# Theta projections, first output and last scores spread between the other steps of an attention kernel, on four stage buffers instead of six

## The chip, the core and the metric

The kernel runs on one core of a Trainium2 chip. Five engines run their own instruction streams and meet at semaphores: TensorE (PE in the profile, with its weight loads as PEld), VectorE (DVE), ScalarE (ACT), GpSimd (POOL) and SyncE (SP), which here issues nearly all transfers. The metric is the device time of one execution in microseconds (us); lower is better.

## What is computed

The reference is a non-local block (dot-product attention over all pixels) on x of shape (2, 256, 80, 80), in float32. With n = 6400 pixels and 128 inner channels:

```python
g_x = _proj(x, g_w, g_b).reshape(b, CI, n).transpose(0, 2, 1)
theta_x = _proj(x, theta_w, theta_b).reshape(b, CI, n).transpose(0, 2, 1)
phi_x = _proj(x, phi_w, phi_b).reshape(b, CI, n)
f = jnp.einsum('bnc,bcm->bnm', theta_x, phi_x)
f_div_C = jax.nn.softmax(f, axis=1)
y = jnp.einsum('bnm,bmc->bnc', f_div_C, g_x)
return _proj(y.transpose(0, 2, 1).reshape(b, CI, h, w), W_w, W_b) + x
```

The softmax runs over axis 1, the pixels n, for each pixel m.

## The kernel before

**Tiles and steps.** The pixels m of an image are cut into 50 tiles of 128, so the two images give tiles T = 0 to 99 (LAST = 99). One tile's scores are a 128 x 6400 array, made in 7 steps of 1024 columns (the last has 256). A score step is three matmul products (phi_lo with theta_hi, phi_hi with theta_lo, phi_hi with theta_hi), since each operand is split into a rounded high part and a low remainder. A product step, probabilities times g, is three products in the same way and is added to `y_sum`.

**A period** is the work of one T: for each step j, TensorE makes score step j of tile T and then product step j of tile T-2. Ahead of step 4 it projects phi and g of tile T+1 (P below). VectorE evicts each score step, keeping its maximum, and adds each product step to `y_sum`; at the end of the period it reduces the maxima to `neg_max`. ScalarE then takes the exponential of the whole tile (`scores`, with its sum), rounds it to `probs_hi` in four chunks (steps 0; 1, 2; 3, 4; 5, 6; `round_hi`) and scales g. GpSimd subtracts to get `probs_lo`, chunk by chunk (`lo_part`). `probs_hi` and `probs_lo` exist once, so chunk k of tile T-1 waits until the product steps of tile T-2 that read it are done.

**Order.** Each engine's stream is written out by hand and runs in order; a wait holds everything behind it on that engine. Two double buffers in PSUM carry TensorE's results: `pair` (scores, projections, theta, output) and `y_pair` (products). The n-th use of `pair` waits until use n-2 is drained (`await_pair`).

**Theta and output.** Theta of an image is made in 8 strips of 800 columns (two halves of 400, from two `stage` buffers of 400 columns each); ScalarE writes `theta_hi` from a strip, VectorE then `theta_lo`, which drains it. The output of an image is 8 strips too: two 400-column halves for each of two channel blocks, which VectorE adds to x (the residual, loaded into the same stage buffers, 400 KB each) and SyncE stores. Before, all 8 theta strips of an image stand in one block ahead of its first tile. The output of image 0 stands in the period T = 52: a strip goes ahead of the step whose product would overwrite its part of `y_sum`. The output of image 1 follows the last products; four of its strips use a free scores tile ("spares").

There are six stage buffers. Loads for output strip j go out on SyncE's queue between stores: a load waits for the store that empties its buffer, and stands behind the wait for the strip that the next store belongs to.

**End.** GpSimd makes `probs_lo` of the last tile except for steps 0 and 1, which VectorE subtracts (`tail_lo_part`).

Of the kernel before, what the change touches and what calls it, by code (L numbers as in the profile page):

```python
# [5 lines left out]
def build_non_local_block(nc, x, g_wT, g_b, theta_wT, theta_b, phi_wT, phi_b, out_wT, out_b, out):  # L6
# [33 lines left out]
    USES = STEPS + 1  # L40
# [3 lines left out]
    STAGES = 6  # L44
# [6 lines left out]
    with ctx:  # L51
# [39 lines left out]

        halves = [pair[i][:, :].rearrange("p (h c) -> p h c", h=2)[:, :, 0:HALF] for i in range(2)]
# [11 lines left out]
        tile0_projected = sem("tile0_projected")  # L104
        tile0_taken = sem("tile0_taken")
# [47 lines left out]
        FIRST_PROJ = 4  # L153
        WEIGHTS = 6

        def output_in(T):

            known = isinstance(T, int) and T > TILES and T <= LAST
            return T // TILES - 1 if known and T % TILES == 2 else None

# [12 lines left out]
        VECTOR_STEPS = 2  # L173
        assert CHUNK_STEPS[0] == (0,) and CHUNK_STEPS[1] == (1, VECTOR_STEPS)

        def lo_chunks(U):

            last = isinstance(U, int) and U == LAST
            return [(k, max(steps[0], VECTOR_STEPS * last)) for k, steps in enumerate(CHUNK_STEPS) if k or not last]

        def lo_count(U, k):

            return U * CHUNKS + k + 1 - (isinstance(U, int) and U == LAST)
# [9 lines left out]
        def extra(T):  # L193
            return sum(STRIPS * (T >= b * TILES) + HB * STRIPS * (T > b * TILES + 2) for b in range(1, B))

        def period_base(T, e):

            return STRIPS + USES * T + e

        def theta_base(b):  # L200
            return period_base(b * TILES, extra(b * TILES - 1)) if b else 0

        def theta_use(b, j):
            return theta_base(b) + j

        def outputs_ahead(T, j):

            return 0 if output_in(T) is None else HB * strips_ahead(j)

        def projection(T, e):  # L210

            return period_base(T - 1, e) + PROJ_AT + outputs_ahead(T - 1, PROJ_AT - 1)

        def use(T, j, e):

            late = j >= PROJ_AT and runs(T)[3]
            return period_base(T, e) + j + late + outputs_ahead(T, j)

        def output_use(b, j, o):

            T = (b + 1) * TILES + 2
            if b < B - 1:
                ahead = next(i for i in range(STEPS) if strips_ahead(i) > j)
                return use(T, ahead, extra(T)) - HB * (strips_ahead(ahead) - j) + o

            return period_base(LAST + 1, extra(LAST)) - 1 + HB * j + o

        def buffer(par, idx):

            return (STRIPS + par * USES + idx) % 2  # L230

        def step_buffer(T, par, j):
            return buffer(par, j + (j >= PROJ_AT and runs(T)[3]))

        def schedule(period, theta):
            for b in range(B):
                theta(b)
                for T in range(b * TILES, (b + 1) * TILES):
                    period(T, T % 2, extra(T))
            for T in range(LAST + 1, LAST + 3):  # L240
                period(T, T % 2, extra(LAST))
# [37 lines left out]
        def _(sp):  # L279
            def load_tile(b, t, par):  # L280

                T = b * TILES + t
                if since(T, 2):

                    sp.wait_ge(phi_ready, T - 1)
                sp.dma_start(x_tile[par][:, :, :], xf[b, :, :, t * P:(t + 1) * P]).then_inc(x_tile_in[par], 16)
# [5 lines left out]
            def load_theta(b, i):  # L292
                u = theta_stage(b, i)
                if u >= STAGES:

                    n = u - STAGES
                    sp.wait_ge(pair_filled, theta_use(n // BLOCKS, n % BLOCKS // 2) + 1)
                load_stage(b, i, u)
# [5 lines left out]
            def load_residual(b, i):  # L304
# [4 lines left out]
                else:  # L309

                    sp.wait_ge(pair_filled, theta_use(B - 1, (BLOCKS + i - STAGES) // 2) + 1)
# [12 lines left out]
            def output(b):  # L324

                for i in range(BLOCKS - 2 * (b == B - 1)):
# [13 lines left out]
                    if b == B - 1 and STAGES <= i < STAGES + 2:  # L340

                        load_residual(b, i + 2 * SPARES)

            load_theta(0, 0)
            load_theta(0, 1)
            load_tile(0, 0, 0)
            load_tile(0, 1, 1)
            for i in range(2, BLOCKS):
                load_theta(0, i)
            for i in range(STAGES):  # L350
                load_theta(1, i)
            load_tile(0, 2, 0)
            load_tile(0, 3, 1)
            for t in range(4, TILES):
                load_tile(0, t, t % 2)

            for t in range(3):
                load_tile(1, t, t % 2)
            for i in range(STAGES, BLOCKS):
                load_theta(1, i)  # L360
            for i in range(STAGES):
                load_residual(0, i)
            for t in (3, 4):
                load_tile(1, t, t % 2)
            output(0)
            load_tile(1, 5, 1)
            for t in range(6, TILES):
                load_tile(1, t, t % 2)
# [17 lines left out]
        def _(pe):  # L386
# [14 lines left out]
            def project(T, par, into, signal):  # L401


                pe.wait_ge(x_tile_in[par], (T - par) * 8 + 16)
                for k in range(KC):
                    nc.tensor.matmul(into[:, 0:P], w_phi[:, k, :], x_tile[par][:, k, :],  # L406
# [342 lines left out]
```

## Time and profile before

| what | us |
|---|---|
| median of 3 runs (range) | 1914.62 (1913.8 to 1916.03) |
| the profiled execution: its time | 1913.66 |
| its span, first to last instruction | 1911.9 |
| TensorE busy | 1896.1 (99%) |
| VectorE, GpSimd, ScalarE busy | 1654.8, 1537.1, 1291.8 |

The span is 1.8 us shorter than the time of the same execution. TensorE is the engine that is busy all along. A busy TensorE is not one at its peak, because the ends of matmuls are modelled; so stretches are compared by the starts of groups in the chain of waits.

### The profile page before, as it was taken

Reading aid. Unit: us, or ns where it says so; the run is one execution under the profiler, and the core shown is the slowest. Engines: PE = TensorE matmul, PEld = TensorE weight load, DVE = VectorE, ACT = ScalarE, POOL = GpSimd, SP = SyncE. Lnnn points to the kernel's source line nnn. Section 1 sums busy time; section 2 is a strip of 40 time slices with the busy share of each in tenths; the row PEclk is TensorE's granted clock in tenths of the full one; section 3 lists DMA queues with packets and bytes.
Section 4 is the critical chain, followed back from the end, with each engine's and each line's share of the span. In section 5 each row is a group of like instructions: output and inputs, shape, how many; then the busy total and the mean of one; then the engine's idle time right before and its main releaser. Section 6 shows DMA issues by size and latency. Waiting matters only on the chain.

```text
span 1911.9 us, 23654 instructions
## 1 busy us (share of the span) xinstructions
PE 1896.1 (99%) x8856; PEld 1561.0 (82%) x8856; DVE 1654.8 (87%) x2550; ACT 1291.8 (68%) x918; POOL 1537.1 (80%) x603
## 2 busy tenths in 40 slices
PE   8999999999999999999999999999999999999998
PEld 5888888888888888888777888888888888888885
DVE  4888888888888888888688888888888888888887
ACT  2777777677677677677555767767767767767762
POOL 0888888888888888888466888888888888888883
PEclk9999999999999999999999999999999999999999
DMA  6000000000000000000443000000000000000106
GB/s 212 9 9 7 9 9 6 9 7 9 9 6 9 9 6 9 9 6 9 142 141 96 7 9 6 9 9 6 9 9 7 9 9 7 9 9 6 61 1 223
DMA packets 52784, 54.53 MB, mean 29 GB/s; under 512 B 3520, under 2 KB 50624, under 8 KB 52672
## 3 DMA queue, kind: packets, MB, share of 16 engines
q1 hardware_dynamic: 51136, 52.44, 8.6%
q8 instruction: 71, 1.16, 0.3%
q10 hardware_dynamic: 1536, 0.59, 0.1%
q14 instruction: 41, 0.34, 0.1%
HBM read 39.91 MB, written 13.11 MB: 28 GB/s over the span
## 4 chain that ended last, share of the span: by engine, by line
PE 97%; DMA 1%; DVE 1%; ACT 0%; SPq 0%; issue 0%; DVEq 0%
PE y_pair L397 44%; PE pair L397 44%; PE pair L480 2%; PE pair L409 2%; PE pair L406 2%; PE pair L422 2%; DMA out_dram<-stage 1%; ACT scores L533 0%; DVE scores L675 0%; DMA stage<-in_x_dram 0%; DMA w_theta<-in_theta_wT_dram 0%; DVE y_sum L687 0%; DVE stage L635 0%; DVE probs_lo L644 0%; DVE theta_lo L714 0%
## 5 line engine op out<-in xcount | busy, mean ns | idle before, releaser
L571 POOL TENSOR_TENSOR probs_lo<-scores,probs_hi 128x2048 fp32r<-128x2048 f32 (+2 forms) x399 | 1453.2, 3669 | 100.0 <-ACT probs_hi L508 100.0
L675 DVE TENSOR_SCALAR_CACHE_REDUCE scores<-pair 128x1024 f32<-128x1024 f32 (+1 forms) x700 | 776.4, 1109 | 125.1 <-PE pair L397 66.3
L508 ACT ACTIVATE probs_hi<-scores 128x2048 fp32r<-128x2048 f32 (+2 forms) x400 | 615.2, 1539 | 324.6 <-PE y_pair L397 321.5
L687 DVE TENSOR_TENSOR y_sum<-y_pair,y_sum 128x1024 f32<-128x1024 f32 (+1 forms) x686 | 761.2, 1110 | 79.8 <-PE y_pair L397 3.9
L533 ACT ACTIVATE scores<-scores,neg_max 128x6400 f32<-128x6400 f32 x100 | 565.9, 5659 | 4.1 <-DVE neg_max L698 4.1
L397 PE MATMUL pair<-theta_hi,phi_lo 128*128 128x512 f32 (+1 forms) x1300 | 409.5, 390 | 3.2 <-DVE scores L675 2.4
L397 PE MATMUL y_pair<-probs_hi,g_lo 128*128 128x512 f32 (+1 forms) x1300 | 400.9, 383 | 3.1 <-DVE y_sum L687 2.4
L397 PE MATMUL pair<-theta_lo,phi_hi 128*128 128x512 f32 (+1 forms) x1300 | 400.0, 383 | 0.0
L397 PE MATMUL y_pair<-probs_lo,g_hi 128*128 128x512 f32 (+1 forms) x1300 | 398.8, 382 | 0.0
L397 PE MATMUL y_pair<-probs_hi,g_hi 128*128 128x512 f32 (+1 forms) x1300 | 398.6, 382 | 0.0
L397 PE MATMUL pair<-theta_hi,phi_hi 128*128 128x512 f32 (+1 forms) x1300 | 398.3, 381 | 0.0
L397 PEld LDWEIGHTS y_pair<-probs_hi,g_lo 128*128 128x128 f32 x1300 | 244.0, 188 | 53.2 <-issue 3.2
L397 PEld LDWEIGHTS pair<-theta_lo,phi_hi 128*128 128x128 f32 x1300 | 244.0, 188 | 52.4
L397 PEld LDWEIGHTS pair<-theta_hi,phi_hi 128*128 128x128 f32 x1300 | 244.0, 188 | 49.2
L397 PEld LDWEIGHTS y_pair<-probs_lo,g_hi 128*128 128x128 f32 x1300 | 244.4, 188 | 48.0
L397 PEld LDWEIGHTS y_pair<-probs_hi,g_hi 128*128 128x128 f32 x1300 | 244.5, 188 | 47.9
L397 PEld LDWEIGHTS pair<-theta_hi,phi_lo 128*128 128x128 f32 x1300 | 230.1, 189 | 44.5 <-DVE scores L675 4.8
L577 POOL TENSOR_TENSOR phi_lo<-phi_full,phi_hi 128x128 fp32r<-128x128 f32 x100 | 45.8, 458 | 236.3 <-ACT phi_hi L511 236.3
L520 ACT ACTIVATE g_scaled<-g_full,inv_sum 128x128 f32<-128x128 f32 x100 | 40.5, 405 | 147.4 <-DVE inv_sum L650 147.4
L511 ACT ACTIVATE phi_hi<-phi_full 128x128 fp32r<-128x128 f32 x100 | 31.1, 311 | 73.2 <-DVE phi_full L614 73.2
L406 PEld LDWEIGHTS pair<-x_tile,w_phi 128*128 128x128 f32 x396 | 59.3, 190 | 8.7 <-DVE scores L675 0.4
L409 PE MATMUL pair<-w_g,x_tile 128*128 128x128 f32 x396 | 60.4, 275 | 0.0
(32 smaller groups left out, 596.3 us busy)
## 6 DMA issues: line engine op xcount, KB each, us to landing
stage<-in_x_dram SPq DMA_DIRECT2D x56, 400.0 KB, 4.2
x_tile<-in_x_dram SPq DMA_DIRECT2D x100, 128.0 KB, 2.2
out_dram<-stage SPq DMA_DIRECT2D x24, 400.0 KB, 3.9
scores<-in_x_dram SPq DMA_DIRECT2D x4, 800.0 KB, 5.3
out_dram<-scores SPq DMA_DIRECT2D x4, 800.0 KB, 4.0
w_theta<-in_theta_wT_dram ACTq DMA_DIRECT2D x1, 128.0 KB, 4.3
w_phi<-in_phi_wT_dram ACTq DMA_DIRECT2D x1, 128.0 KB, 5.7
w_g<-in_g_wT_dram ACTq DMA_DIRECT2D x1, 128.0 KB, 6.2
```

The costliest lines, as they stand in the source:

```text
L397: last = nc.tensor.matmul(into[:, at - start(j):at - start(j) + width], stationary[:, :], moving[:, at:at + width], start=i == 0, stop=i = ...
L406: nc.tensor.matmul(into[:, 0:P], w_phi[:, k, :], x_tile[par][:, k, :], start=k == 0, stop=k == KC - 1)
L409: last = nc.tensor.matmul(into[:, BANK:BANK + CI], x_tile[par][:, k, :], w_g[:, k, :], start=k == 0, stop=k == KC - 1)
L422: last = nc.tensor.matmul(halves[n % 2][:, h, :], w_out[:, o * P:(o + 1) * P], y_sum[:, at:at + HALF], start=True, stop=True)
L480: last = nc.tensor.matmul(halves[n % 2][:, h, :], w_theta[:, k, :], stage[:, u % STAGES, k, :], start=k == 0, stop=k == KC - 1)
L508: nc.scalar.activation(chunk(probs_hi, k), chunk(scores[q], k), ACT.Copy).then_inc(hi_ready, 1)
L520: nc.scalar.activation(g_scaled[:, :], g_full[q][:, :], ACT.Copy, scale=inv_sum[q][:, :])
L533: nc.scalar.activation(scores[q][:, :], scores[q][:, :], ACT.Exp, bias=neg_max[q][:, :], accum_out=row_sum[q][:, :]).then_inc(exp_done, 1)
L571: nc.gpsimd.tensor_tensor(probs_lo[:, columns], scores[q][:, columns], probs_hi[:, columns].bitcast(f32), ALU.subtract).then_inc(lo_ready, 1)
L577: nc.gpsimd.tensor_tensor(phi_lo[par][:, :], phi_full[:, :], phi_hi[par][:, :].bitcast(f32), ALU.subtract).then_inc(phi_ready, 1)
L675: nc.vector.tensor_scalar(columns_of(scores[par], j), pair[step_buffer(T, par, j)][:, 0:end(j) - start(j)], 0.0, None, ALU.add, ALU.max, a ...
L687: made = nc.vector.tensor_tensor(columns_of(y_sum, j), products_of, columns_of(y_sum, j), ALU.add)
```

## The change

1. **Four stage buffers** (`STAGES = 4`), for theta, for residuals and for stores.
2. **Head.** SyncE issues the weights in its own queue: `w_theta` first, then stage buffers 0 and 1, `w_phi`, `w_g`, buffers 2 and 3, the rest when buffers come free. TensorE first runs two matmuls on a memset tile (`WARM`). Theta strip 0 goes first, then the projections of tiles 0 and 1 (from stage buffer 0), then the other strips with the score steps of tile 0 between them as soon as their strips are there. These strips use `y_pair`, with semaphores of their own.
3. **Theta of image 1** stands in the period T = 49, two strips after each of the steps 3, 4, 5 and 6.
4. **Output of image 0** stands in the periods T = 51 (strips 0 to 3, after steps 1, 2, 4, 6) and T = 52 (strips 4 to 7, ahead of steps 1, 3, 4, 5).
5. **Last scores.** At T = 99 the score steps run two steps (`LEAD`) ahead of the products.
6. **End.** VectorE subtracts step 1 of the last tile alone, after all of tile 98's additions; GpSimd takes step 0. The reciprocal of the last sum stands ahead of product step 3 of tile 98, one step earlier.

```diff
-    STAGES = 6
+    WARM = (512, 384)
+    STAGES = 4
+        LEAD = 2
+        THETA_AFTER = {3: (0, 1), 4: (2, 3), 5: (4, 5), 6: (6, 7)}
+        OUTPUT_AFTER = {1: (0,), 2: (1,), 4: (2,), 6: (3,)}
+        OUTPUT_BEFORE = {1: (4,), 3: (5,), 4: (6,), 5: (7,)}
+        def walk(theta, project, score, products, output, close):
+            theta(0, 0)
+            project(0)
+            project(1)
+            step = 0
+            for j in range(1, STRIPS):
+                theta(0, j)
+                while strips_before_step(step) <= j:
+                    score(0, step)
+                    step += 1
...
+                ahead = LEAD if T == LAST else 0
+                for j in range(STEPS + ahead):
+                    if j == PROJ_AT and proj:
+                        project(T + 1)
...
+                    if multiplies and j >= ahead:
+                        products(T - 2, j - ahead)
+                    if T == TILES - 1:
+                        for i in THETA_AFTER.get(j, ()):
+                            theta(1, i)
+                    if T == TILES + 1:
+                        for i in OUTPUT_AFTER.get(j, ()):
+                            output(0, i)
...
-                if is_last(T + 1):
-                    tail_lo_part(1)
+                if T == LAST + 1:
+                    tail_lo_part(VECTOR_STEP)
```

**Where instructions move, 1: TensorE at theta of image 1.** `pair0` and `pair1` are the two buffers. Before, the period T = 49 ends with its short step 6, and the eight strips follow in one block:

```order
L397 MATMUL pair1<-theta_hi,phi_hi1 128x256
L397 MATMUL y_pair1<-probs_hi,g_lo1 128x256
L397 MATMUL y_pair1<-probs_lo,g_hi1 128x256
L397 MATMUL y_pair1<-probs_hi,g_hi1 128x256
L480 MATMUL pair0<-stage,w_theta 128x400 x4
L480 MATMUL pair1<-stage,w_theta 128x400 x4
```

Now, around step 4 of the same period:

```order
L421 MATMUL y_pair0<-probs_hi,g_hi1 128x512 x2
L508 MATMUL pair1<-stage,w_theta 128x400 x4
L508 MATMUL pair0<-stage,w_theta 128x400 x4
L439 MATMUL pair1<-x_tile0,w_phi 128x128 x2
L442 MATMUL pair1<-w_g,x_tile0 128x128 x2
L421 MATMUL pair0<-theta_hi,phi_lo1 128x512 x2
```

The score step that follows the projection writes the buffer that the strip just ahead of the projection filled.

**2: SyncE at the output of image 0.** Before:

```order
L333 DMA out_dram<-stage 128x2x400 [waits pair_drained]
L290 DMA stage<-in_x_dram 128x2x400 [waits stage_out5]
L333 DMA out_dram<-stage 128x2x400
L290 DMA stage<-in_x_dram 128x2x400 [waits stage_out0]
L333 DMA out_dram<-stage 128x2x400 [waits pair_drained]
```

Now:

```order
L358 DMA out_dram<-stage 128x2x400 [waits pair_drained]
L309 DMA stage<-in_x_dram 128x2x400 [waits stage_out3]
L358 DMA out_dram<-stage 128x2x400
L309 DMA stage<-in_x_dram 128x2x400 [waits stage_out0]
L305 DMA x_tile<-in_x_dram 128x2x128 [waits phi_ready]
```

The pattern is the same, but the load behind the first store of strip j (the one that waits for `pair_drained`) fetched the second half for strip j+2 before and fetches the second half for strip j+1 now.

**3: VectorE at the end.** The rows begin with the additions of tile 98. Before:

```order
L687 TENSOR_TENSOR y_sum<-y_pair,y_sum 128x1024 [waits y_filled] x4
L650 RECIPROCAL inv_sum<-row_sum 128x1 [waits exp_done]
L687 TENSOR_TENSOR y_sum<-y_pair,y_sum 128x1024 [waits y_filled]
L644 TENSOR_TENSOR probs_lo<-scores,probs_hi 128x1024 [waits hi_ready]
L687 TENSOR_TENSOR y_sum<-y_pair,y_sum 128x1024 [waits y_filled]
```

Now:

```order
L717 TENSOR_TENSOR y_sum<-y_pair,y_sum 128x1024 [waits y_filled] x3
L691 RECIPROCAL inv_sum<-row_sum 128x1 [waits exp_done]
L717 TENSOR_TENSOR y_sum<-y_pair,y_sum 128x1024 [waits y_filled] x3
L717 TENSOR_TENSOR y_sum<-y_pair,y_sum 128x256 [waits y_filled]
L685 TENSOR_TENSOR probs_lo<-scores,probs_hi 128x1024 [waits hi_ready]
```

The reciprocal, which waits for the last exponential, stands one addition earlier, and one subtraction is left, behind the additions.

## Rows read from the trace of the kernel before

**Rows 1.** The page's busy times, and a table by stretches (columns: first line).

```profile
PE 1896.1 (99%) x8856; PEld 1561.0 (82%) x8856; DVE 1654.8 (87%) x2550; ACT 1291.8 (68%) x918; POOL 1537.1 (80%) x603
...
0.00:10.00 10.00, 4.97 (x8) 2.66 (x9) 0.00 (x0) 1.49 (x2) 0.20 (x4) 1.00 0.77 231
```

**Rows 2.** Chain of waits at the start (start us, us, what).

```profile
0.74 4.25 DMA w_theta<-in_theta_wT_dram
...
5.03 13.99 PE pair L480 x32
...
43.60 5.74 ACT scores L533 x2
...
50.71 3.04 PE pair L397 x12
```

**Rows 3.** Timeline of weight loads, first theta strips (start us, us, engine, line).

```profile
6.53 0.34 PEld L480 LDWEIGHTS pair<-stage,w_theta 128*128 128x128 f32 x1 [0.33 <-issue]
...
10.53 0.34 PEld L480 LDWEIGHTS pair<-stage,w_theta 128*128 128x128 f32 x1 [0.33 <-issue]
...
13.27 5.11 PEld L480 LDWEIGHTS pair<-stage,w_theta 128*128 128x128 f32 x16 [0.26 <-issue]
```

**Rows 4.** Chain of waits between the images.

```profile
919.65 21.49 PE pair L480 x64
941.14 1.39 PE pair L397 x6
...
952.50 0.45 PE pair L409 x4
...
959.14 1.39 PE pair L397 x6
...
977.15 2.70 PE pair L422 x8
...
1018.42 1.39 PE pair L397 x6
```

**Rows 5.** Timeline, theta strip 0 of image 1: its eviction.

```profile
922.37 0.93 ACT L559 ACTIVATE theta_hi<-pair,bias_theta 128x800 fp32r<-128x800 f32 x1 [1.36 <-PE pair L480]
923.33 1.05 DVE L714 SCALAR_TENSOR_TENSOR theta_lo<-pair,bias_theta,theta_hi 128x800 fp32r<-128x800 f32 x1 [2.39 <-ACT theta_hi L559]
```

**Rows 6.** A store's issue; stage loads' median us to landing: image 1's theta, output.

```profile
989.47 0.37 SPq L333 DMA_DIRECT2D out_dram<-stage  x1
...
stage<-in_x_dram SPq DMA_DIRECT2D x16, 400.0 KB, 3.9
...
stage<-in_x_dram SPq DMA_DIRECT2D x7, 400.0 KB, 4.7
DMA to landing us min/median/max: 2.6/4.6/5.9
```

**Rows 7.** Timeline at the end (start us, us, engine, line).

```profile
1863.88 1.27 ACT L508 ACTIVATE probs_hi<-scores 128x1280 fp32r<-128x1280 f32 x1 [1.51 <-PE y_pair L397]
...
1865.12 5.66 ACT L533 ACTIVATE scores<-scores,neg_max 128x6400 f32<-128x6400 f32 x1
...
1870.89 1.06 ACT L508 ACTIVATE probs_hi<-scores 128x1024 fp32r<-128x1024 f32 x1
...
1874.44 10.78 POOL L571 TENSOR_TENSOR probs_lo<-scores,probs_hi 128x1024 fp32r<-128x1024 f32 x3 [1.34 <-ACT probs_hi L508]
...
1875.83 2.08 DVE L644 TENSOR_TENSOR probs_lo<-scores,probs_hi 128x1024 fp32r<-128x1024 f32 x1
...
1877.96 0.73 PE L397 MATMUL y_pair<-probs_hi,g_lo 128*128 128x512 f32 x2 [0.63 <-DVE probs_lo L644]
```

**Rows 8.** L571 at the end (ns min/median/max); mean ns over the whole run.

```profile
L571 POOL TENSOR_TENSOR probs_lo<-scores,probs_hi x3: 2389/2926/5548, 1874.4 to 1882.3; 128x1024 fp32r<-128x1024 f32 x1, 128x2048 fp32r<-128x2048 f32 x1, 128x1280 fp32r<-128x1280 f32 x1
...
L571 POOL TENSOR_TENSOR probs_lo<-scores,probs_hi 128x2048 fp32r<-128x2048 f32 x199 | 920.4, 4653 | 2.5 <-ACT probs_hi L508 2.5
...
L675 DVE TENSOR_SCALAR_CACHE_REDUCE scores<-pair 128x1024 f32<-128x1024 f32 x600 | 734.9, 1225 | 125.1 <-PE pair L397 66.3
```

More of the change, by code:

```diff
@@ L203, in theta_use @@
[L203 to L217, printed above, removed]
-        def output_use(b, j, o):
[L221 to L241, printed above, removed]
+        def strips_before_step(j):
+            return sum(i * STRIP < end(j) for i in range(STRIPS))
@@ new lines, in build_non_local_block, with number, theta_use @@
+        pair_use = {}
+        def number(*key):
+            pair_use[key] = len(pair_use)
+        walk(theta=lambda b, j: number("theta", b, j) if b else None,
+             project=lambda T: number("project", T),
+             score=lambda T, j: number("score", T, j),
+             products=lambda U, j: None,
+             output=lambda b, j: [number("output", b, j, o) for o in range(HB)],
+             close=lambda T: None)
+        def theta_use(j):
+            return pair_use["theta", 1, j]
@@ L243, in y_buffer, with projection, use @@
+        def projection(T):
+            return pair_use["project", T]
+        def use(T, j):
+            return pair_use["score", T, j]
+        def output_use(b, j, o):
+            return pair_use["output", b, j, o]
         def y_buffer(par, j):
@@ L485, in _, with score @@
-            schedule(period, theta)
+            def score(T, j):
+                par, n = T % 2, use(T, j)
+                await_pair(n)
+                if j == 0:
+                    pe.wait_ge(phi_ready, T + 1)
+                if T == 0:
+                    pe.wait_ge(theta_drained, strips_before_step(j))
+                if T == TILES:
+                    pe.wait_ge(pair_drained, theta_use((end(j) - 1) // STRIP) + 1)
+                parts = ((phi_lo[par], theta_hi), (phi_hi[par], theta_lo), (phi_hi[par], theta_hi))
+                product(pair[n % 2], parts, j).then_inc(pair_filled, 1)
@@ L591, in period @@
                 if proj:
-                    phi_part(T + 1, 1 - par)
+                    phi_part(T + 1, T % 2 ^ 1)
                 if softmax:
@@ L722 @@
+            nc.vector.memset(scores[1][:, 0:BANK], 1.0).then_inc(warm_ready, 1)
+            dve.wait_ge(theta_bias_in, 16)
+            walk(theta, project, score, products, output_strip, close)
 _OUT = ((2, 256, 80, 80), 'float32')
```

396 lines of the change are left out of this document (199 added, 197 removed).

## The prediction

> **What bounds the kernel now.** I read the page's busy times first, then the chain of waits in three places: the start, the joint between the two images, and the end. TensorE is busy 99% of the span [rows 1], and between these places nothing moves: a period is 959.14 - 941.14 = 18.00 us [rows 4], and the changed order of every other period is the same. So the change can only win or lose where TensorE waits, or where it is made to wait.
>
> The unit for what follows: a projection is two groups of 0.45, so 0.9 [rows 4]; a period is 6.25 full steps and one projection, so a full step (scores and products) is (18.00 - 0.9) / 6.25 = 2.74, and the short step 6 is 0.68. Theta of image 1 takes 21.49 for eight strips, 2.69 each, with no wait among them; an output strip is 2.70 [rows 4]. The stretch with the output of image 0, from 977.15 to 1018.42, is 41.27; less one period and eight strips (18.00 + 21.6) that leaves 1.67 of waiting, 0.2 a strip [rows 4].
>
> **Change, part by part.**
>
> *Head.* TensorE began at 5.03, when `w_theta` had landed [rows 2]. Its granted clock reads 1.00 from the start [rows 1], but the weight loads tell more: six intervals from 6.53 to 10.53 are 0.667 each, while 16 loads later on take 5.11, 0.32 each [rows 3]. The first strip ran at half rate, 1.2 GHz, and the rate doubled behind it. The strip has 8 loads, so 5.33 at half rate and 2.67 at full, and ended near 10.4.
>
> Now two warm-up matmuls start after a memset, at about 1.1. Their 896 columns at the half-rate price of 400 (two loads, 1.33) are 3.0, so they end at 4.1, before the data are there: they cost nothing. `w_theta` moves to the head of SyncE's queue and pushes the first stage loads back by one issue; I take the start of strip 0 as unchanged, 5.0. What the warm-up can give back is between nothing and 5.33 - 2.67 = 2.67. Before, the rate rose behind matmuls that ran without a break from 5.03; the warm-up lays 3.0 of such work ahead of the strip, so I expect the rise within the strip and take 1.8 of the 2.67: strip 0 ends at 8.6.
>
> From there to the first exponential, before: 43.60 - 10.4 = 33.2 [rows 2]. Now: seven strips (18.8), two projections (1.8) and 6.25 score steps of 1.39 (8.7) are 29.3 on TensorE; evictions hide beside it, because strips and score steps alternate. Three things are added. Strip 2's buffers come free only when the projections have read buffer 0, and its loads then need some 4 us beside strip 1 (2.69): about 1.2. Score step 5 needs strip 7 evicted, 2.1 after its end [rows 5], and only step 4 (1.39) lies between: 0.7. The last evictions and the maximum are some 2.0 (the full eviction is 1.23, rows 8). That makes 33.2 again. So the exponential starts 1.8 earlier, and what hangs on it (7.1 from 43.60 to the score step at 50.71, through the reciprocal that VectorE waits for [rows 2]) shifts with it. I take **-1.7**. Bounds: rate already up at strip 0 and no wait at strip 2, -3.7; rate up only after strip 0, about 0.
>
> The Trainium skill (TensorE: Matmul & The Clock Gate, Part 1) says that the moment at which the rate rises varies from run to run with where the start falls. By that, the term would lie anywhere between the two cases of strip 0 (-2.6 to +0.1) instead of at -1.7.
>
> *Theta of image 1.* The strips themselves cost the same 21.5. But a strip is drained by two engines in turn: ScalarE starts 0.03 after its end, and VectorE is through at 923.33 + 1.05 = 924.38, 2.1 after the strip's end near 922.3 [rows 5]. In one block the next strip (2.69) covers that. In the new order two places don't cover it. Strip 1 is followed by a projection (0.9) in the other buffer, then by score step 4 in strip 1's own: TensorE waits 2.1 - 0.9 = 1.2. Strip 5 is followed by the short step 6 (0.68), then strip 6 needs strip 5's buffer: 1.4. Elsewhere a full step covers it (2.74). Loads don't decide: strips 6 and 7 find theirs some 4 us after strips 4 and 5, which the wait covers. A restart after a wait costs a little more; I take **+2.9** (2.4 to 3.4). Before, this cost nothing.
>
> *Output of image 0.* With four buffers, the second half of strip j+1 is loaded only behind the first store of strip j, that is after VectorE has drained strip j (about 1.1) and the store has been issued (0.4, rows 6). With a landing time L, VectorE can drain the first channel block of strip j+1 about 1.5 + L + 1.1 after strip j's end; the next score step needs that buffer, and TensorE is there after the work s between the two strips plus 2.70. So the wait is about L - s. Strips 0, 1, 2 and 5 have nearly two steps (5.5 or more) ahead of them: covered, 0.2 each as now. Four are tight: strip 3 (a step and the short one, s = 3.4), strip 4 (s = 2.74), strip 6 (a step and a projection, 3.6), strip 7 (2.74); together 12.5. L was 3.9 in the median where theta loads came in pairs and 4.7 where output strips crowded, with 2.6 and 5.9 as ends [rows 6]. The same bytes now spread over two periods, so I take 4.1: four waits of together 3.9, plus 0.8 for the others, less the 1.67 of before: **+3.0**. At 3.9 it is +2.2, at 4.7 +5.4, at 2.6 about 0, at 5.9 +10.
>
> *End.* The score steps of T = 99 finish 2.7 earlier, yet the exponential doesn't start earlier: ScalarE's stream has the last rounding of tile 98 ahead of it, which waits for product step 6 of tile 97 (1863.88 to 1865.15, then the exponential at 1865.12 [rows 7]). That product step stays where it was, and step 4's, for the chunk before, comes later; the exponential starts about 0.3 late, 1865.4. What was late before was the second subtraction on VectorE: done at 1877.91, the product at 1877.96 [rows 7]. It had begun at 1875.83 and took 2.08; GpSimd's subtraction of 2.39 from 1874.44 ended at 1876.83, and VectorE was done 1.08 after that, while GpSimd's next one took 5.55 instead of 4.65 [rows 7, 8]. So the two engines' subtractions exclude each other. Now GpSimd takes step 0 when it is rounded (1870.89 + 1.06 + 0.3 = 1872.3), g's remainder, and from about 1875.1 to 1877.5 step 2. VectorE's reciprocal waits for the exponential until 1871.3, with additions 3 to 6 of tile 98 behind it (three of 1.23, a short one, and a wait for TensorE between): its subtraction is ready at about 1876.0, in the middle of GpSimd's. It ends at 1877.5 + 1.1 = 1878.6: **+0.7**. If VectorE comes first, the product starts near 1876.9: -1.1. The upper bound is +1.2.
>
> The Trainium skill (SBUF — State Buffer, Who interferes with whom) has a VectorE instruction with two SBUF inputs and a GpSimd instruction that reads SBUF hold one port in turn, whoever issues first. By that the term is +0.7; if both merely slowed down (2.08 from 1876.0) it would be +0.2. GpSimd's 5.55 speaks for the rule.
>
> Residuals at the end: strips 6 and 7 are now reloaded behind strips 2 and 3, over three strips ahead of use, so they are hidden.
>
> *Sum:* -1.7 + 2.9 + 3.0 + 0.7 = +4.9. The profiled execution took 1913.66, so the changed one would take 1918.6; the median of the runs shown is 0.96 above that execution, which gives **1919.5**. A measurement of this kernel tells a difference from none at about 0.2%, 3.8 us.
>
> **Rivals.**
>
> 1. *The loads land early enough.* Four loads decide; at L below 3.8 the sum falls under 3.8, and the kernel isn't measurably slower. At L = 3.3 (few other transfers under way) the output term is +0.6 and the time 1917.1. For it: 2.6 occurs. Against it: a store is always issued just ahead, and the median with pairs is 3.9.
> 2. *The loads land as in the crowded stretch,* 4.7 or more: +5.4 instead of +3.0, 1921.9, and at 5.2 some 1924. For it: loads and stores still alternate on one queue. Against it: the same bytes have two periods instead of one.
> 3. *The head wins more:* rate up at strip 0, no wait for strip 2: -3.7, 1917.5. With the end's -1.1 as well, 1915.7. Against it: before, the rate rose only behind a whole strip of work, more than the warm-up's 3.0, and four buffers can't hold strip 2.
> 4. *The change doesn't do what it says at the end:* I count this as what happens: the scores come earlier and the exponential doesn't. If it did start 2.7 earlier, the time would be 1916 to 1917.
>
> **How the numbers follow.** The forecast (L from 3.8 to 4.4, 1918.3 to 1920.7) 0.45; rival 1 0.22; rival 2 0.20; rivals 3 and 4 together 0.13. Slower by over 0.2% (above 1918.45) is rival 2 and nearly all of the forecast, 0.60; faster by over 0.2% would need the head's best case and no waits at theta, which the order of buffers excludes unless I misread it, 0.05; within 0.2% the rest, 0.35. The range takes in rival 1's and 3's single cases and rival 2's near one: 1915.5 to 1923.5.
>
> **What the new profile would show.** Head: the first exponential at about 41.9; the weight loads of strip 0 half at one spacing and half at the other. Theta: in T = 49 a wait of 1.2 in front of score step 4 and of 1.4 in front of strip 6, released by `theta_lo`. Output: VectorE waiting for stage loads at strips 3, 4, 6 and 7, TensorE behind it, with strips 4 and 7 the longest. End: the exponential of tile 99 no earlier against the last products, VectorE's one subtraction over 2 us long. It would be wrong if theta's waits were missing, or if the exponential moved ahead of the last rounding.

## The result, and the profile after

| what | before | after |
|---|---|---|
| median of 6 runs each (range), us | 1914.45 (1913.24 to 1916.03) | 1922.98 (1920.93 to 1924.14) |
| the profiled execution: time, span, us | 1913.66, 1911.9 | 1922.85, 1921.1 |
| ratio after to before (95% interval) | | 1.0038 (1.0028 to 1.0048) |

The change makes the kernel slower by 0.4%, more than the 0.2% that can be told. The time lies 3.5 us above the predicted 1919.5, near the upper end of the range (1923.5).

The busy times of the page hardly differ from [rows 1]:

```profile
PE 1899.9 (99%) x8860; PEld 1561.9 (81%) x8860; DVE 1653.8 (86%) x2550; ACT 1292.0 (67%) x918; POOL 1539.1 (80%) x604
```

So I followed the 9.2 us between the two profiled executions from stamp to stamp in the chains of waits:

| stretch and its end stamp | before | after | predicted | measured |
|---|---|---|---|---|
| head: first exponential | 43.60 | 43.90 | -1.7 | +0.30 |
| theta of image 1: first score step of T = 50 | 941.14 | 944.61 | +2.9 | +3.17 |
| output of image 0: first score step of T = 53 | 1018.42 | 1026.40 | +3.0 | +4.51 |
| end: last tile's product step 1 | 1877.96 | 1886.77 | +0.7 | +0.83 |
| last stores: end of the span | 1911.9 | 1921.1 | 0 | +0.39 |

Each entry in the last column is the difference of the stamps less what had gathered before; it sums to 9.2.

**Head.** The chain of waits at the start, which answers to [rows 2] (start us, us, what):

```profile
1.23 4.34 DMA stage<-in_x_dram
5.57 0.14 issue
5.71 5.44 PE y_pair L508 x8
...
12.96 3.25 DMA stage<-in_x_dram
16.21 0.14 issue
16.35 2.92 PE y_pair L508 x8
...
40.43 1.64 PE pair L421 x6
...
43.90 5.75 ACT scores L559 x2
```

Strip 0 waits for a stage buffer now, not for `w_theta`, and starts at 5.71 instead of 5.03. It takes 5.44, no less than at half rate before. Strip 2 waits for its data, as predicted. The weight loads of strip 0 (answering to [rows 3]; in brackets the idle time of the loader and what ended it):

```profile
5.68 0.50 PEld L508 LDWEIGHTS y_pair<-stage,w_theta 128*128 128x128 f32 x2 [2.02 <-issue]
6.51 0.34 PEld L508 LDWEIGHTS y_pair<-stage,w_theta 128*128 128x128 f32 x1 [0.33 <-issue]
7.17 0.34 PEld L508 LDWEIGHTS y_pair<-stage,w_theta 128*128 128x128 f32 x1 [0.33 <-issue]
8.44 0.50 PEld L508 LDWEIGHTS y_pair<-stage,w_theta 128*128 128x128 f32 x2 [0.93 <-DMA stage<-in_x_dram]
9.27 0.34 PEld L508 LDWEIGHTS y_pair<-stage,w_theta 128*128 128x128 f32 x1 [0.33 <-issue]
9.93 0.34 PEld L508 LDWEIGHTS y_pair<-stage,w_theta 128*128 128x128 f32 x1 [0.33 <-issue]
```

They are 0.66 apart to the end of the strip (6.51 to 7.17, 9.27 to 9.93), 1.2 GHz: the warm-up, which ran from 1.45 to 4.80, did not bring the rate to 2.4 GHz here, though the granted clock reads 1.00. And the second half of the strip started at 8.44, when stage buffer 1 had landed, which the prediction had not looked at. At half rate that cost only 0.1 (5.44 for 5.33); at full rate it would have cost more, as the runs on the head below show.

**Theta of image 1.** The timeline of TensorE shows the two waits that were predicted at 1.2 and 1.4, ahead of score step 4 and of strip 6, both ended by the drain:

```profile
920.34 0.73 PE L421 MATMUL pair<-theta_hi,phi_lo 128*128 128x512 f32 x2 [1.21 <-DVE theta_lo L737]
...
938.97 5.64 PE L508 MATMUL pair<-stage,w_theta 128*128 128x400 f32 x16 [1.40 <-DVE theta_lo L737]
```

**Output of image 0.** VectorE's timeline: it waits for stage loads ahead of exactly the four strips that were called tight (3, 4, 6 and 7):

```profile
991.80 2.01 DVE L676 SCALAR_TENSOR_TENSOR stage<-pair,bias_out,stage 128x800 f32<-128x800 f32 x2 [1.26 <-DMA stage<-in_x_dram]
998.49 2.01 DVE L676 SCALAR_TENSOR_TENSOR stage<-pair,bias_out,stage 128x800 f32<-128x800 f32 x2 [1.25 <-DMA stage<-in_x_dram]
...
1014.09 2.01 DVE L676 SCALAR_TENSOR_TENSOR stage<-pair,bias_out,stage 128x800 f32<-128x800 f32 x2 [1.43 <-DMA stage<-in_x_dram]
1021.56 2.01 DVE L676 SCALAR_TENSOR_TENSOR stage<-pair,bias_out,stage 128x800 f32<-128x800 f32 x2 [2.08 <-DMA stage<-in_x_dram]
```

The chain of waits has the loads that ended them, with their landing times; they answer to [rows 6]:

```profile
987.23 4.50 DMA stage<-in_x_dram
994.27 4.14 DMA stage<-in_x_dram
...
1009.57 4.44 DMA stage<-in_x_dram
...
1016.55 4.93 DMA stage<-in_x_dram
```

They took 4.50 in the mean, not the 4.1 that I had chosen. From T = 51 to T = 53 the starts are 1026.40 - 962.65 = 63.75 apart; less two periods (36.0) and eight strips (21.6) that leaves 6.15 of waiting, against 1.67 [rows 4]. TensorE's own timeline has the four waits at 0.91, 0.93, 0.67 and 1.76, together 4.27; the other 1.9 is mostly the score step behind each of the eight strips, which takes 1.55 to 1.66 in the chain instead of 1.39.

**End.** The rows that answer to [rows 7], from the timeline (start us, us, engine, line):

```profile
1873.56 5.64 ACT L559 ACTIVATE scores<-scores,neg_max 128x6400 f32<-128x6400 f32 x1
...
1883.24 10.79 POOL L609 TENSOR_TENSOR probs_lo<-scores,probs_hi 128x1024 fp32r<-128x1024 f32 x3
...
1883.87 2.85 DVE L685 TENSOR_TENSOR probs_lo<-scores,probs_hi 128x1024 fp32r<-128x1024 f32 x1
...
1886.77 0.73 PE L421 MATMUL y_pair<-probs_hi,g_lo 128*128 128x512 f32 x2 [1.38 <-DVE probs_lo L685]
```

T = 99 began at 1854.70, so the exponential starts 18.86 into it; before it was 1865.12 - 1846.73 = 18.39. It came no earlier, although its scores did. VectorE's one subtraction takes 2.85, behind GpSimd's that began at 1883.24.

### The profile page after: what moved, and what is told of

Its sections match the earlier page's. It is cut to its first block, busy times and chain, and to the rows that moved or that the text cites. A ratio compares the mean times of both kernels' runs of the same rounds, so it can differ in the third digit from the quotient of the medians.

```text
span 1921.1 us, 23660 instructions
## 1 busy us (share of the span) xinstructions
PE 1899.9 (99%) x8860; PEld 1561.9 (81%) x8860; DVE 1653.8 (86%) x2550; ACT 1292.0 (67%) x918; POOL 1539.1 (80%) x604
## 4 chain that ended last, share of the span: by engine, by line
PE 97%; DMA 1%; DVE 1%; ACT 0%; issue 0%; SPq 0%; DVEq 0%
PE y_pair L421 44%; PE pair L421 44%; PE pair L442 2%; PE pair L439 2%; PE pair L457 2%; DMA stage<-in_x_dram 1%; PE y_pair L508 1%; PE pair L508 1%; DVE stage L676 0%; ACT scores L559 0%; DVE scores L703 0%; DVE theta_lo L737 0%; ACT theta_hi L574 0%; DVE y_sum L717 0%; DVE probs_lo L685 0%
```

## Experiments

The theory by now: of the 9.2, some 4.5 are loads that stand too far back in SyncE's queue, 3.2 are drains that too little work covers, 0.8 lie in the order at the end, and the head brought nothing because strip 0 ran at half rate and its second half waited for data. Its rival: spreading the strips costs by itself. Times are medians; the ratio is against the kernel before on the same chip. Differences within a stretch are read from the profiled executions.

### Six buffers again (e1)

```diff
-    STAGES = 4
+    STAGES = 6
```

> The changed kernel, with six stage buffers in place of four and nothing else altered. Theory (the waits at the output of image 0 come from the load of strip j+1 standing behind the drain and the store of strip j, which six buffers put one strip earlier): in the stretch with that output, from T = 51 to T = 53, TensorE's waiting falls from 6.15 to about 1.7 us; at the head strip 2 finds its data (1.0 of waiting gone). The two waits at theta of image 1 (1.2 and 1.4) stay, since they wait for a drain of the PSUM buffer and not for data. Sum: 1922.85 - 4.5 - 1.0 = 1917.4. Rival (spreading the strips between the steps costs by itself, whatever the buffers): the output stretch keeps its 6 us of waiting and the time stays near 1922.

Measured: 1916.43, ratio 1.0001 (0.9992 to 1.0010). A table by stretches from 961 to 1027 us (length, then busy time of PE and the other engines, granted clock, DMA share, GB/s), first of the changed kernel:

```profile
961.00:1027.00 66.00, 61.73 (x251) 43.70 (x250) 50.58 (x70) 26.26 (x20) 36.91 (x14) 1.00 0.56 176
```

With six buffers:

```profile
961.00:1027.00 66.00, 66.00 (x268) 47.39 (x267) 55.13 (x77) 32.04 (x20) 38.59 (x15) 1.00 0.52 166
```

TensorE has no idle time left there. From T = 51 to T = 53 the waiting fell from 6.15 to 1.59 (1020.39 - 961.20 = 59.19, less 57.6). The waits of 1.2 and 1.4 at theta stay, as expected. The first exponential is at 42.47. Spreading the output costs nothing by itself; with six buffers the changed kernel ties with the one before.

### Four buffers, the load ahead of the wait (e2)

In the loop over the 400-column halves i that stores the output of image 0:

```diff
+                    if b < B - 1 and i >= 2 and i % 2 == 0 and i - 1 + STAGES < BLOCKS:
+                        load_residual(b, i - 1 + STAGES)
                     if i % 2 == 0:
...
-                    if b < B - 1 and i >= 1 and i - 1 + STAGES < BLOCKS:
+                    if b < B - 1 and i % 2 == 1 and i - 1 + STAGES < BLOCKS:
```

> The changed kernel on its four buffers; SyncE issues the load of the first half of strip j+1 ahead of its wait for strip j's drain, and nothing else is altered. Of the load pairs that decide the four tight output strips, one half moves; the second half of strip j+1 still needs strip j's first store. Theory (the place in the queue is what makes the loads late): the waits at the strips where the moved half is the one that VectorE waits for fall by about 1 each, 6.15 to 3 to 4 us in all, time 1920 to 1921. Rival (what counts is the half that has to wait for its buffer to be stored, so only the number of buffers helps): the waits stay at 6 and the time at 1922.9.

Measured: 1917.88, ratio 1.0010 (1.0001 to 1.0018), better than either side expected. (The half that the edit moves is the second of strip j+1, not the first, as the expectation has it.) SyncE's queue in the changed kernel at strip 3 (a store, then the load that strip 4 waits for):

```profile
993.84 0.38 SPq L358 DMA_DIRECT2D out_dram<-stage  x1
994.27 0.47 SPq L309 DMA_DIRECT2D stage<-in_x_dram  x1
```

And here, where strip 3 is drained at about the same time and both of strip 4's loads stand ahead of strip 3's stores:

```profile
989.02 0.38 SPq L309 DMA_DIRECT2D stage<-in_x_dram  x1
...
990.11 0.37 SPq L309 DMA_DIRECT2D stage<-in_x_dram  x1
992.78 0.90 SPq L360 DMA_DIRECT2D out_dram<-stage  x2
```

The load is issued 4 us earlier, and TensorE is busy 66.00 of 66.00 there; 1.56 of waiting is left from T = 51 to T = 53, as with six buffers. My expectation had the moved half still waiting for the first store of the strip before; it needs the second store of the strip before that, which was through by then. So the number of buffers was only half of the cause: four are enough for the output if no load stands behind a drain that it doesn't need.

### Theta in two groups of four (e3, e9)

With six buffers, and in addition:

```diff
-        THETA_AFTER = {3: (0, 1), 4: (2, 3), 5: (4, 5), 6: (6, 7)}
+        THETA_AFTER = {3: (), 4: (0, 1, 2, 3), 5: (), 6: (4, 5, 6, 7)}
```

> The kernel of the run with six buffers, and in addition the theta strips of image 1 in two groups of four (0 to 3 after step 4, 4 to 7 after step 6) in place of four groups of two. Theory (the waits of 1.2 and 1.4 at theta are strips whose drain only 0.9 and 0.68 of other work covers; behind a strip of 2.69 it is covered): both go, TensorE's waiting from T = 49 to T = 50 falls by 2.6 and the time by 2.6 to 3 against the run with six buffers, to about 1914.6. Against it: a group of four needs eight stage buffers in a row, so the third and fourth strip of a group could wait for loads instead, up to 1.5 each, which would leave the time where it was.

Measured: 1912.94, ratio 0.9986 (0.9977 to 0.9995): on the same chip 3.5 below the run with six buffers, and the fastest kernel of this study, faster than the one before by about 0.1%, which is less than the 0.2% named above. The chain of waits has each group in one piece:

```profile
914.76 10.75 PE pair L508 x32
...
928.96 10.80 PE pair L508 x32
```

32 matmuls in 10.75 are four strips of 2.69 with no wait. So the 2.6 at theta were the two drains. (0.4 of the 3.5 is the head, at 42.09 against 42.47.)

The same groups on four buffers, with the load of the output ahead of the wait as above (the two diffs together):

> Four stage buffers, the load ahead of the wait for the drain (as in the run e2), and in addition the theta strips of image 1 in two groups of four. With six buffers the same regrouping took the median from 1916.43 to 1912.94. Theory (theta's waits are drains that the regrouping covers, but on four buffers the third strip of each group waits for its data: its load starts when the first strip has been read, 2.7 before it is needed, and lands in about 4): two waits of 1.3 to 1.8 for the stage loads take the place of the waits of 1.2 and 1.4, time 1917 to 1918.5, against 1917.88 without the regrouping. Rival (the buffers don't matter at theta): 1914.5.

Measured: 1917.18, ratio 1.0016 (1.0007 to 1.0025). TensorE's timeline:

```profile
921.91 5.67 PE L510 MATMUL pair<-stage,w_theta 128*128 128x400 f32 x16 [0.87 <-DMA stage<-in_x_dram]
...
937.14 5.67 PE L510 MATMUL pair<-stage,w_theta 128*128 128x400 f32 x16 [0.68 <-DMA stage<-in_x_dram]
```

Loads take the drains' place at the third strip of each group, 1.55 in all (less than I expected) for 2.6, and the ratio can't be told from the 1.0010 without the regrouping. Here the number of buffers does matter.

### The head (e5, e4, e7, e12)

Without the warm-up:

```diff
-    WARM = (512, 384)
+    WARM = ()
```

> The changed kernel without its two warm-up matmuls. It tells what the warm-up was worth in the changed kernel's own starts. Theory (the rate then doubled only behind strip 0, as without any warm-up): strip 0's weight loads are 0.667 apart all through, strip 0 starts at 5.7 and ends at 11.0, the first exponential is at 43.9 (or 0.5 later, if the rate rises later than in the changed kernel's profile), time 1923.0 to 1923.5. Rival (the warm-up shortened strip 0 in most starts and the profile of the changed kernel shows an unlucky one): 1 to 1.5 slower than the changed kernel, 1924 to 1924.5.

Measured: 1922.77, ratio 1.0041 (1.0027 to 1.0055), first exponential at 44.20. It can't be told from the changed kernel, so the warm-up as it stands is worth nothing that can be measured. A longer one:

```diff
-    WARM = (512, 384)
+    WARM = (512, 512, 256)
```

> The changed kernel with warm-up matmuls of 512, 512 and 256 columns in place of 512 and 384, so that they end at about 5.9 us, when the first stage buffer has landed (5.57), instead of 4.8. Theory (the warm-up gave nothing because a pause of 0.9 stood between it and strip 0): the rate doubles at the start of strip 0 or within it, its weight loads are 0.33 apart for at least half of the strip, strip 0 ends 1.5 to 2.5 earlier, and the first exponential starts at about 42 instead of 43.90: 1921. Rival (the rate rises only behind a whole strip, however the warm-up lies): the loads of strip 0 stay 0.667 apart, the strip starts 0.2 later, 1923.

Measured: 1921.63, ratio 1.0030 (1.0018 to 1.0041), which can't be told from the changed kernel's 1.0038; first exponential at 42.44. Its weight loads of strip 0:

```profile
5.66 0.97 PEld L508 LDWEIGHTS y_pair<-stage,w_theta 128*128 128x128 f32 x4 [0.41 <-issue]
8.18 0.97 PEld L508 LDWEIGHTS y_pair<-stage,w_theta 128*128 128x128 f32 x4 [1.55 <-DMA stage<-in_x_dram]
```

Four loads in 0.97 are full rate from the start of the strip. Yet the second half starts at 8.18, hardly before the 8.44 of the changed kernel: it waits for stage buffer 1. The pause ahead of strip 0 is not the whole story either: the run without the lead (below) has the short warm-up, unchanged, and ran strip 0 at full rate:

```profile
5.71 0.97 PEld L508 LDWEIGHTS y_pair<-stage,w_theta 128*128 128x128 f32 x4 [2.05 <-issue]
8.07 0.97 PEld L508 LDWEIGHTS y_pair<-stage,w_theta 128*128 128x128 f32 x4 [1.39 <-DMA stage<-in_x_dram]
```

So the moment of the rise differs between executions of the same head. Over the six profiled executions with the short warm-up and four buffers the first exponential lies between 42.52 and 44.34, in the mean 43.42; before it was 43.60. What sets the best case is the load, as the next two show. The longer warm-up, with the three weight loads taken from SyncE's queue and issued by ScalarE:

```diff
+            act.dma_start(w_theta[:, :, :], theta_wT.rearrange("(k p) c -> p k c", p=P)).then_inc(theta_weights_in, 16)
             act.dma_start(bias_theta[:, :], theta_b.rearrange("(p a) -> p a", a=1)).then_inc(theta_bias_in, 16)
+            act.dma_start(w_phi[:, :, :], phi_wT.rearrange("(k p) c -> p k c", p=P)).then_inc(weights_in, 16)
+            act.dma_start(w_g[:, :, :], g_wT.rearrange("(k p) c -> p k c", p=P)).then_inc(weights_in, 16)
             act.dma_start(bias_phi[:, :], phi_b.rearrange("(p a) -> p a", a=1)).then_inc(weights_in, 16)
             act.dma_start(bias_g[:, :], g_b.partition_broadcast(P)).then_inc(weights_in, 16)
```

> The kernel with the longer warm-up (512, 512 and 256 columns), and in addition the three weight loads (theta, phi, g) issued by ScalarE ahead of and between its biases, so that SyncE issues stage buffers 0 and 1 first. Theory (at the head strip 0 is bound by data: stage 0 landed at 5.6 and stage 1 at 8.2 to 8.7, because three weight loads share their queue): stage 0 is there at about 5.0 and stage 1 at about 7.5, strip 0 ends near 8.6 to 9.0 instead of 9.6, and the first exponential comes 0.5 to 1.0 earlier than with the longer warm-up alone (42.44), time 1921. Rival (the transfers' sum sets the landing, not the queue): stage 1 lands at 8.2 or later and the exponential stays at 42.4.

Measured: 1921.55, ratio 1.0035 (1.0022 to 1.0049), again no gain that can be told. Strip 0 had no wait for buffer 1 any more, but the rate rose within the strip, and the projections then waited 0.47 for a bias; first exponential 43.05, later than either side expected. Moving that bias up to the second place, with six buffers and theta in groups of four:

```diff
             act.dma_start(bias_theta[:, :], theta_b.rearrange("(p a) -> p a", a=1)).then_inc(theta_bias_in, 16)
+            act.dma_start(bias_g[:, :], g_b.partition_broadcast(P)).then_inc(weights_in, 16)
...
-            act.dma_start(bias_g[:, :], g_b.partition_broadcast(P)).then_inc(weights_in, 16)
```

> The kernel with six buffers and theta in two groups of four (1912.94, first exponential at 42.09 in its profile), with the longer warm-up, and with the weights issued by ScalarE, whose queue has the broadcast bias of g second instead of last. In the run e7 strip 0 no longer waited for stage 1, but the rate rose only 1.1 after its start, and the projections then waited 0.47 for that bias. Theory (strip 0 ended no earlier than 9.6 because stage 1 landed at 8.1 to 8.7): with the rate up at its start strip 0 ends at 8.0 to 8.6, and the first exponential starts at 40.6 to 41.2; with a late rise, as in e7, at 41.5 to 42. Time 1911.5 to 1912.5. Rival (another load, of phi's or g's weights, takes the place of stage 1): the projections wait for it, the exponential is at 41.5 or later even with the early rise, 1912.9.

Measured: 1918.84, ratio 1.0016 (1.0007 to 1.0025); 5.9 slower than the same kernel with the changed kernel's head (1912.94, ratio 0.9986; the two ran on different chips). TensorE's timeline:

```profile
5.87 2.85 PE L505 MATMUL y_pair<-stage,w_theta 128*128 128x400 f32 x8
13.62 1.22 PE L436 MATMUL pair<-stage,w_phi 128*128 128x128 f32 x4 [4.90 <-DMA bias_phi<-in_phi_b_dram]
14.63 1.06 PE L439 MATMUL pair<-w_g,stage 128*128 128x128 f32 x4
```

Strip 0 took 2.85 and was done at 8.7: with the data there and the rate up, it ends where the prediction had put it. But the rival won, and by far: the bias of phi, 0.5 KB, now issued last, landed 10.05 after its issue, and TensorE stood 4.90 for it. The first exponential was at 48.52. The projections wait for four loads by one semaphore, and the last of them counts, however small.

### The end (e6, e11, e10)

VectorE's subtraction of step 1 ahead of the last addition of tile 98 (moved from the end of the period into `products`):

```diff
+                if U == LAST - 1 and j == STEPS - 1:
+                    tail_lo_part(VECTOR_STEP)
...
-                if T == LAST + 1:
-                    tail_lo_part(VECTOR_STEP)
```

> The changed kernel with VectorE's subtraction of step 1 of the last tile (2.85 us, done at 1886.72 in its profile) ahead of the addition of step 6 of tile 98 instead of behind it. Its operand is rounded at about 1882.8, and GpSimd's subtraction of step 2 begins at 1883.24. Theory (the two engines' subtractions exclude each other, and the one that begins first goes first): VectorE's begins at about 1882.8 and takes 1.1 to 1.6 instead of 2.85, the last tile's product step 1 begins 1.5 to 2.5 earlier, GpSimd's step 2 ends later but is not needed so soon; 1920.4 to 1921.4. Rival (the place of the addition sets the rest: with the addition 1.1 to 2 late, the last tile's step 0 waits for its PSUM buffer): same time as the changed kernel, 1923.

Measured: 1922.82, ratio 1.0042 (1.0027 to 1.0058): nothing. The rows:

```profile
1883.00 10.80 POOL L609 TENSOR_TENSOR probs_lo<-scores,probs_hi 128x1024 fp32r<-128x1024 f32 x3
...
1883.33 3.15 DVE L685 TENSOR_TENSOR probs_lo<-scores,probs_hi 128x1024 fp32r<-128x1024 f32 x1
```

It was issued 0.3 after GpSimd's, so GpSimd's still went first. The expectation's rival held too: TensorE then waited 1.77 for the addition that now stands behind the subtraction, and the last tile's product step 1 came 32.47 after the start of T = 99, against 32.07 in the changed kernel. One addition further up (`j == STEPS - 2` in the same diff):

> The changed kernel with VectorE's subtraction of step 1 of the last tile ahead of the additions of steps 5 and 6 of tile 98. In the run e6 it was issued 0.3 after GpSimd's and took 3.15. Now it is issued before its operand is rounded, so it starts within 0.1 of that, some 0.4 ahead of GpSimd's subtraction of step 2. Theory (whoever begins first goes first, the other stands): VectorE's takes 1.1 to 1.6, and GpSimd's, 2.40 before, 3.0 to 3.6. The addition of step 5 then comes 1.6 late and the last tile's step 0 waits for it, so the time moves by less than 0.5. Rival (both run side by side, each slower): VectorE's takes over 2 again.

One execution, 1923.05. VectorE's subtraction and GpSimd's next instruction, the small one for g:

```profile
1881.91 1.22 DVE L685 TENSOR_TENSOR probs_lo<-scores,probs_hi 128x1024 fp32r<-128x1024 f32 x1 [0.87 <-ACT probs_hi L535]
...
1881.92 1.53 POOL L627 TENSOR_TENSOR g_lo<-g_scaled,g_hi 128x128 fp32r<-128x128 f32 x1
```

Now VectorE's takes 1.22, and GpSimd's small one 1.53 instead of the 0.45 that it took in the changed kernel, 1.08 more. So the two exclude each other here too, and in each of these runs the one issued first went first, though in this single execution by 0.01 only. The end gains nothing: the additions behind are late, TensorE waits 2.60 for one and comes back at half rate (the last section), and the last tile's product step 1 comes 33.30 in instead of 32.07.

The lead at T = 99:

```diff
-        LEAD = 2
+        LEAD = 0
```

> The changed kernel with the score steps of T = 99 no longer ahead of the products (a lead of 0 in place of 2). Theory (the exponential of tile 99 waits on ScalarE behind the last rounding of tile 98, which hangs on product step 6 of tile 97, so the lead brings nothing): counted from TensorE's first score step of T = 99, the exponential starts 0 to 0.4 earlier than the 18.86 of the changed kernel (1854.70 to 1873.56), time 1922.6 to 1923. Rival (the lead is what holds the exponential at its place): it starts 1 to 2.7 later and the time is 1924 to 1925.7.

Measured: 1922.71, ratio 1.0045 (1.0031 to 1.0059). The exponential:

```profile
1873.21 5.65 ACT L559 ACTIVATE scores<-scores,neg_max 128x6400 f32<-128x6400 f32 x1
```

T = 99 began at 1854.88, so it starts 18.33 in, 0.53 earlier than with the lead; the last tile's product step 1 comes 31.56 in instead of 32.07. The lead costs 0.5 instead of bringing 2.7, and is some 0.5 of the end's 0.83; without it 0.3 is left (31.56 against 31.23 before). The medians, 1922.71 and 1922.98, can't tell this.

### All repairs together (e8)

Six buffers, the load ahead of the wait, theta in groups of four, the longer warm-up and the subtraction ahead of the last addition:

> The changed kernel with six buffers, the load ahead of the wait for the drain, theta strips in two groups of four, the longer warm-up and VectorE's subtraction ahead of the last addition. If each part adds up: against the run with six buffers and two groups of four (1912.94), the head of that run already had the doubled rate in its profile, so the warm-up brings 0 to 0.7 there; the load order nothing (the output stretch has no such wait left); the subtraction 1.5 to 2.5 if it works alone. 1910 to 1912.5, against 1914.5 to 1915.7 for the kernel before. Rival (the repairs hide behind each other): 1912.9.

Measured: 1913.14, ratio 0.9992 (0.9983 to 1.0001), above the 1910 to 1912.5 expected if the parts add up; it can't be told from the 1912.94 (ratio 0.9986) of six buffers and groups of four alone. Its first exponential is the earliest of all, 41.52, but those 0.57 are nearly all that its parts had left to give: the other run's strip 0 was at full rate too, the output stretch had no wait left, and the subtraction had brought nothing alone.

## Why the prediction was right or wrong

**Direction and size.** Slower was right, and theta and the output were its two large terms, as forecast. Between the profiled executions the sum was 4.3 too low (+4.9 for +9.2): 2.0 in the head, 1.5 in the output, 0.3 at theta, 0.1 at the end and 0.4 behind it. That the median missed by only 3.5, and stayed within the range, is luck: the prediction added the 0.96 by which the median before lay above its profiled execution, and after the change that distance is 0.13.

**Head: wrong.** The step that failed is "strip 0 ends at 8.6", which took 1.8 of the 2.67 as won. It had two errors. The strip's second half needs stage buffer 1, and in none of the profiled executions with SyncE's new order of loads did that half start before 7.98, so even at full rate the strip ends no earlier than about 9.4. And the rise within the strip was a choice in the middle of a range whose late end came as often. The measured term is +0.3 in the profiled execution and between -1.1 (42.52) and +0.7 (44.34) in others with the same head. "The start of strip 0 as unchanged" was wrong as well: 5.71, and 5.16 to 5.74 in the six executions, since the stage load now stands behind `w_theta`, one issue (0.5) later. The rest of the head, 33.2 from the end of strip 0 to the exponential, was 43.90 - 11.14 = 32.8.

The Trainium skill (TensorE: Matmul & The Clock Gate, Part 1), with its rule that the rise moves with where the start falls, agrees: of the six executions one had the rate up at strip 0's start (42.52), and two rose only behind the strip (43.90 and 44.34). The bounds of -2.6 to +0.1 that I worked out from it were still too good: the best was -1.1, because the load cuts the gain, and the worst +0.7.

**Theta of image 1: right.** +3.17 for +2.9, at the two places and with the waits named (1.21 and 1.40; most of the rest is slower restarts behind them, 1.65 for 1.39 and 5.64 for 5.39). Regrouping shows that it was these drains.

**Output of image 0: mechanism right, size off.** The four strips hold, and so does what they wait for. By the form L - s the landing times give (4.50 + 4.14 + 4.44 + 4.93) - 12.5 = 5.5, with 0.8 for the others 6.3, measured 6.15; but that closeness is partly luck, since the four waits themselves are 4.27 and the rest 1.9. The mis-sized term is L: I took 4.1, it was 4.50, which over four waits is 1.6. In the changed kernel the six loads issued right behind a store took 4.1 to 4.9 (4.4 in the mean), the other six 3.3 to 4.7 (4.0); all four that decide are of the first kind, and I had taken L from medians over both. Whether the store is the reason was not tried. Rival 2 (L of 4.7 or more) was the nearer one.

Two readings behind that term were wrong. The "2.6 and 5.9 as ends" were misread: that row counts stores too, and the loads alone took 3.6 to 5.2 in that stretch, so "2.6 occurs" spoke for rival 1 without ground. Rival 1's +0.6 at L = 3.3 is also too much: by its own form only strips 4 and 7 wait, 0.56 each, which gives about +0.3. One word of the step was wrong too: it spoke of four buffers, and the run on four buffers with the loads moved up shows that the place in the queue is what made them late.

**End: right in sum.** +0.83 for +0.7. The exponential was 0.47 late (predicted 0.3), which the run without the lead shows to be the lead's cost, and the subtraction was held behind GpSimd's. The Trainium skill (SBUF — State Buffer, Who interferes with whom) gave +0.7 by its rule of one port held in turn; the traces agree in both orders, 2.85 and 3.15 where GpSimd's began first, 1.22 where VectorE's did, with GpSimd's 0.45 then stretched to 1.53.

**What I left out:** +0.39 behind the last products. The last stores are issued 1921.1 - 1916.11 = 5.0 before the end of the span, and were 1911.9 - 1907.27 = 4.6 before it. It goes with the number of buffers: 4.6 in all four profiled executions with six, 4.7 to 5.3 in all with four. Why is not shown.

## What to carry to other kernels

When a projection or an output strip is spread between other steps, count for each place what drains its PSUM buffer and how much work stands between: 2.1 us of drain behind 0.9 or 0.68 of work cost 1.2 and 1.4, behind a strip of 2.69 nothing. Before buffers are added, look at what each load stands behind in its queue: moving a load ahead of a wait that it didn't need brought as much at the output as two more buffers (1.56 and 1.59 of waiting left, from 6.15). And a faster rate or a warm-up brings only what the data behind it allow, so look for the landing of every load that the sped-up stretch reads.

## What was not expected of the hardware

A pause can take the rate away again. In the run with the subtraction two additions up, TensorE waited 2.60, and the groups of two that take 0.62 took 1.05 afterwards. Here the granted clock shows it too: 0.50 from 1884.40 to 1887.10 (1.2 GHz), 1.00 ahead of the pause.

```profile
1884.42 1.19 PE L421 MATMUL y_pair<-probs_hi,g_lo 128*128 128x512 f32 x2 [2.60 <-DVE y_sum L719]
1885.41 1.05 PE L421 MATMUL y_pair<-probs_lo,g_hi 128*128 128x512 f32 x2
1886.27 1.05 PE L421 MATMUL y_pair<-probs_hi,g_hi 128*128 128x512 f32 x2
...
1887.79 0.62 PE L421 MATMUL y_pair<-probs_lo,g_hi 128*128 128x512 f32 x2
```

By the group at 1887.79 it was back, with about 1.4 lost (2.70 from the first of these to 1887.12 instead of 1.45, and 0.67 instead of 0.54 behind it). Behind the pause of 4.90 at the head the projections' groups took 1.06 instead of 0.61, with the clock at 0.50 as well.

The run without the lead has a third case at its last tight output strip: behind a wait of 2.00 the rate first held and fell 1.0 later (granted clock 0.54 from 1022.30 to 1026.00). From the end of that wait to the first score step of T = 53 it took 1026.43 - 1021.27 = 5.16, against 1026.40 - 1022.66 = 3.74 in the changed kernel, so the fall cost 1.4 on top of the wait. Other pauses left the rate as it was: in the changed kernel groups of 0.62 or 0.63 followed the waits of 1.38 and 1.76.

The second surprise is the 0.5 KB bias that landed 10.05 after its issue, behind four larger loads in its queue; as the second of three there, between the other two biases, it took 4.2 in the changed kernel. Why it took so long was not tried.
